# A graph attention stage: node facts two blocks ahead, three product banks, the same-node matrix on VectorE

### Which function is being tuned?

```python
w_m = (efeat @ W_msg + b_msg).reshape(E, 16, 16)
w_a = (efeat @ W_attn + b_attn).reshape(E, 16, 16)
h_src = feat[src][:, :, None]
e1 = w_m * h_src
e2 = w_a * h_src
ex = jnp.exp(e2 - segment_max(e2, dst)[dst])
attn = ex / segment_sum(ex, dst)[dst]
ft = segment_sum(e1 * attn, dst).sum(axis=1)
x = layernorm(x + ft)
# two relational graph convolutions, log_softmax, x = layernorm(x + ...)
```

### What was edited?

SP loads a block's row facts two steps ahead instead of one, and stores the run rows of each block to memory; `run_rows` becomes a ring of three. The same-node matrix is built by VectorE instead of GpSimd. ScalarE copies the sums before the scaled matrix, and makes the record pieces at the end of its step. PE uses three banks instead of two for VectorE's products, three of them made a step ahead, and a fourth ahead of the transposes. Four small matmuls per block that kept the block's first and last run rows are dropped; those rows are fetched from memory after the last block, and the decay between blocks is worked out in another layout. VectorE's multiplication by the exponentials is done in two halves, each with its own signal. In the middle stage VectorE takes over GpSimd's part of the division, and PE sums over features instead of a VectorE reduction.

```diff
-        run = ctx.enter_context(nc.sbuf_tensor("run_rows", [128, CHANNELS], F32))
+        run = ring("run_rows", [128, CHANNELS])
-        vec_ps, act_ps = m.psum[0:2], m.psum[2]
+        vec_ps, act_ps = (m.psum[0], m.psum[1], m.psum[6]), m.psum[2]
...
             def _(sp):
-                    q1, u1, n1 = shifted_by(q, u, 1)
+                    qn, un, nn = shifted_by(q, u, 2)
+                    if is_block(nn):
+                        at_least(sp, shifted, nn - 2)
+                        sp.dma_start(row_facts[un]..., m.row_table[bass.ds(nn, 1), :]...).then_inc(facts_in[un], 16)
...
-                    if is_block(n1):
-                        at_least(sp, shifted, n1 - 2)
-                        sp.dma_start(row_facts[u1]..., m.row_table[bass.ds(n1, 1), :]...).then_inc(facts_in[u1], 16)
+                    if is_block(o1):
+                        sp.wait_ge(run_taken, o1 + 1)
+                        sp.dma_start(m.row_peaks[bass.ds(o1 * 128, 128), :], run[v1][:, :]).then_inc(peaks_out[v1], 16)
...
             def _(pool):
-                    fetch_x(range(u * SLOTS, u * SLOTS + 4))
-                    if is_block(n):
-                        pool.wait_ge(facts_in[u], 16 * q + 16)
-                        at_least(pool, summed, n - 2)
-                        nc.gpsimd.tensor_scalar(same[u][:, :], row_facts[u][:, 1, :], m.own_end[:, n:n + 1], None, ALU.is_equal).then_inc(nodes_marked, 1)
-                    fetch_x(range(u * SLOTS + 4, u * SLOTS + SLOTS))
+                    fetch_x(range(u * SLOTS, u * SLOTS + SLOTS))
...
+                for u in range(RING):
+                    pool.wait_ge(peaks_out[u], 16 * (BLOCKS // RING))
+                pool.indirect_dma_start(first_peak[:, :], None, m.row_peaks, bass.IndirectOffsetOnAxis(m.first_end[:, 0:1], 0)).then_inc(first_in, 16)
+                pool.dma_start(prev_peak[1:BLOCKS, :], m.row_peaks...[0:BLOCKS - 1, 127, :]).then_inc(prev_in, 16)
...
             def _(act):
-                    chunk_low()
...
                     times_source(0)
-                    if is_block(n2):
-                        (edge_ids copy, as below)
                     for i in range(1, NA - 1):
                         times_source(i)
-                    chunk_high()
-                    chunk_mid()
-                    if is_block(n):
-                        (same_first copy, as below)
                     if is_block(o2):
                         act.wait_ge(summed, o2 + 1)
                         at_least(act, out_stored[v2], 16 * p2)
                         a.activation(stored[v2][:, :], sums_ps[:, :], ACT.Copy).then_inc(out_ready, 1)
                     if is_block(n):
+                        act.wait_ge(nodes_marked, n + 1)
+                        at_least(act, summed, n - 2)
+                        a.activation(same_first[u][:, :], same[u][:, :], ACT.Copy, scale=m.lead[:, bass.ds(n, 1)]).then_inc(first_ready, 1)
+                    if is_block(n2):
+                        act.wait_ge(picked, n2 + 1)
+                        a.activation(m.edge_ids[:, bass.ds(n2, 1), :, :]..., ids[u2], ACT.Copy).then_inc(kept, 1)
+                    if is_block(n):
                         act.wait_ge(run_turned, n + 1)
-                        at_least(act, ends_made, n)
-                        a.activation(run[:, :], back_ps, ACT.Copy, scale=m.is_end[:, bass.ds(n, 1)]).then_inc(run_taken, 1)
+                        at_least(act, run_held, n - 2)
+                        at_least(act, peaks_out[u], 16 * q)
+                        a.activation(run[u][:, :], back_ps, ACT.Copy, scale=m.is_end[:, bass.ds(n, 1)]).then_inc(run_taken, 1)
                     times_source(NA - 1)
+                    chunk_low()
+                    chunk_high()
+                    chunk_mid()
...
             def _(pe):
                             if s == 0:
-                                pe.wait_ge(weighed, o + 1)
+                                pe.wait_ge(weighed, 2 * o + 1)
...
+                            if s == SLOTS // 2:
+                                pe.wait_ge(weighed, 2 * o + 2)
...
-                        at_least(pe, vec_made, b * NV + max(i - 1, 0))
-                        t.matmul(made_at(vec_ps[i % 2], VEC_PARTS[i]), ...).then_inc(vec_weights, 1)
+                        at_least(pe, vec_made, b * NV + i - 2)
+                        t.matmul(made_at(vec_ps[i % 3], VEC_PARTS[i]), ...).then_inc(vec_weights, 1)
+                    weigh_for_vec(n, u, 3)
                     if is_block(n1):
                         (eight transposes of codes[u1])
-                    for i in (2, 3):
-                        weigh_for_vec(n, u, i)
+                    weigh_for_vec(n, u, 4)
                     add_slots(v2, o2, [EARLY])
-                    for i in range(4, NV):
-                        weigh_for_vec(n, u, i)
+                    weigh_for_vec(n, u, 5)
                     add_slots(v2, o2, [EARLY + 1])
                     weigh_for_act(0)
-                    add_slots(v2, o2, range(EARLY + 2, SLOTS - 1))
+                    add_slots(v2, o2, range(EARLY + 2, SLOTS))
                     (two transposes of row_peak[u])
-                    add_slots(v2, o2, [SLOTS - 1])
...
-                        t.matmul(run_ps, same[u][:, :], run[:, :], start=True, stop=True).then_inc(run_held, 1)
-                        for h in range(2):
-                            last = t.matmul(ends_ps[:, h, bass.ds(n, 1), :]..., run[:, h * 128:(h + 1) * 128], same[u][:, 0:128:127], start=True, stop=True)
-                        last.then_inc(ends_made, 1)
-                    for i in range(2):
+                        t.matmul(run_ps, same[u][:, :], run[u][:, :], start=True, stop=True).then_inc(run_held, 1)
+                    for i in range(3):
                         weigh_for_vec(n1, u1, i)
                     add_slots(v1, o1, range(0, EARLY))
...
             def _(dve):
                         (products and maxima of block n, copy_predicated of block n + 2)
+                    if is_block(n):
+                        dve.wait_ge(facts_in[u], 16 * q + 16)
+                        at_least(dve, summed, n - 2)
+                        v.tensor_tensor(same[u][:, :], row_facts[u][:, 1, :], m.own_end[:, bass.ds(n, 1)].broadcast_to([128, 128]), ALU.is_equal).then_inc(nodes_marked, 1)
                         (record pieces, scan of block n)
                     if is_block(o1):
-                        dve.wait_ge(raised, 2 * o1 + 2)
-                        v.tensor_tensor(pair[v1][:, :, 1, :], pair[v1][:, :, 1, :], pair[v1][:, :, 0, :], ALU.mult).then_inc(weighed, 1)
+                        for h in range(2):
+                            half = slice(h * (SLOTS // 2), (h + 1) * (SLOTS // 2))
+                            dve.wait_ge(raised, 2 * o1 + h + 1)
+                            v.tensor_tensor(pair[v1][:, half, 1, :], pair[v1][:, half, 1, :], pair[v1][:, half, 0, :], ALU.mult).then_inc(weighed, 1)
...
# middle stage
-                for c in BY_POOL:
-                    (GpSimd multiplies rows[:, part(c), 0:2, :] by inverse)
+                for c in range(PARTS):
+                    pe.wait_ge(divided, c + 1)
+                    for i in range(FEATS):
+                        last = t.matmul(node_sum_ps[:, part(c), :], m.ident[0:NP, 0:NP], rows[:, part(c), 1, i * FEATS:(i + 1) * FEATS], start=(i == 0), stop=(i == FEATS - 1))
+                last.then_inc(node_summed, 1)
...
-                    chain(v.tensor_reduce(node_sum[:, part(c), :], q.rearrange("p b (i o) -> p b o i", o=FEATS), X, ALU.add))
```

More of the change, by code:

```diff
@@ L130, in build @@
         m.records = nc.dram_tensor("records", (ALL_EDGES, RECORD), F32, kind="Internal").ap()
+        m.row_peaks = nc.dram_tensor("row_peaks", (ROWS, CHANNELS), F32, kind="Internal").ap()
         m.row_sums = nc.dram_tensor("row_sums", (ROWS, 4 * 128), F32, kind="Internal").ap()
@@ L147, in build @@
         m.is_end = sb("is_end", [128, BLOCKS])
-        m.ones_col = sb("ones_col", [BLOCKS, 128])
         m.first_end = sb("first_end", [BLOCKS, 1], I32)
-        m.decay = sb("decay", [128, 2, BLOCKS])
+        m.decay = sb("decay", [BLOCKS, CHANNELS])
         m.decay_whole = sb("decay_whole", [128, 2, BLOCKS])
@@ L344, in _ @@
                 chain(nc.gpsimd.memset(m.peak[RING - 1][:, :, 128:129], LOWEST))
-                chain(nc.gpsimd.memset(m.ones_col[:, :], 1.0))
                 chain(nc.gpsimd.iota(id_i[:, :], pattern=[[1, 1]], base=0, channel_multiplier=1))
@@ L551, in attention @@
         same_first = ring("same_node_first", [128, 128])
-        run = ctx.enter_context(nc.sbuf_tensor("run_rows", [128, CHANNELS], F32))
-        begins = ctx.enter_context(nc.sbuf_tensor("chain_begins", [BLOCKS, 2, BLOCKS], F32))
+        run = ring("run_rows", [128, CHANNELS])
+        first_peak = ctx.enter_context(nc.sbuf_tensor("first_peak", [BLOCKS, CHANNELS], F32))
```

(85 more changed lines are left out.)

17 lines of the change are left out of this document (7 added, 10 removed).

### What did one profiled run look like?

How to read it: one execution, slowest core, us unless ns; L and a number is a source line. 1 busy time by engine, 2 the same in 40 slices (tenths; PEclk the granted TensorE clock), 3 DMA queues, 4 the chain that set the end, 5 groups by cost and what they waited for, 6 DMA issues and landing times. The chain is left out here.

```text
span 3156.1 us, 41139 instructions
## 1 busy us (share of the span) xinstructions
PE 2501.4 (79%) x9682; PEld 1211.6 (38%) x9682; DVE 2537.1 (80%) x3595; ACT 2060.8 (65%) x5902; POOL 2104.7 (67%) x1916
## 2 busy tenths in 40 slices
PE   0268888888888888888888962799999559999990
PEld 0133333333333333334444442444444234444440
DVE  7278989888888988989999958588888628888883
ACT  0177878787877877878888822566666236666651
POOL 8688888888888888885333223577777157777743
PEclk9579999999999999999999975899999759999995
DMA  2122232232322322322111122443443023333320
GB/s 74 48 69 79 78 83 74 69 82 79 79 79 78 83 73 70 80 76 79 52 52 58 49 59 67 112 101 99 103 103 97 35 60 91 93 93 93 87 70 18
DMA packets 160182, 238.48 MB, mean 76 GB/s; under 512 B 52469, under 2 KB 108098, under 8 KB 159854
## 3 DMA queue, kind: packets, MB, share of 16 engines
q1 hardware_dynamic: 89364, 178.41, 18.1%
q0 software_dynamic: 70736, 59.17, 10.5%
HBM read 170.08 MB, written 67.14 MB: 75 GB/s over the span
## 5 line engine op out<-in xcount | busy, mean ns | idle before, releaser
L665 POOL DMA_INDIRECT record<-in_x,edge_in x758 | 881.8, 1163 | 218.7 <-issue 205.6
L1568 POOL DMA_INDIRECT got<-projected,message_at x720 | 701.6, 974 | 302.3 <-issue 217.6
L811 PE MATMUL bank<-pair,same_node 128*128 128x512 f32 x1722 | 849.4, 599 | 0.0
L720 ACT ACTIVATE pair<-bank,runs 128x32 f32<-128x32 f32 x3936 | 729.2, 341 | 167.3 <-PE bank L823 165.7
L1601 PE MATMUL bank<-hot,x_parts 128*128 128x512 bf16 x2808 | 661.6, 381 | 36.8 <-ACT hot L1635 36.8
L892 DVE TENSOR_TENSOR pair<-bank,runs 128x512 f32<-128x512 f32 x738 | 474.4, 684 | 90.4 <-PE bank L831 87.0
L1601 PEld LDWEIGHTS bank<-hot,x_parts 128*128 128x128 bf16 x2808 | 276.7, 102 | 388.5 <-issue 131.7
L811 PEld LDWEIGHTS bank<-pair,same_node 128*128 128x128 f32 x1722 | 325.9, 195 | 249.4 <-issue 231.5
L1631 ACT ACTIVATE distance<-layer_facts,minus_line 128x1024 bf16<-128x1024 f16 x312 | 341.0, 1140 | 34.3 <-DMA layer_facts<-fact_table 30.9
L1701 DVE SCALAR_TENSOR_TENSOR typed<-layer_facts,group_no,bank 128x512 f32<-128x512 uint8 x312 | 233.1, 747 | 141.3 <-PE bank L1609 133.8
L936 DVE TENSOR_TENSOR pair<-pair,bank 128x2048 f32<-128x2048 f32 x123 | 280.6, 2281 | 55.5 <-PE bank L867 55.5
(11 more groups left out here) (332 smaller groups left out, 3138.8 us busy)
## 6 DMA issues: line engine op xcount, KB each, us to landing
layer_facts<-fact_table SPq DMA_DIRECT2D x156, 512.0 KB, 3.7
row_sums<-stored SPq DMA_DIRECT2D x123, 256.0 KB, 2.1
records<-record SPq DMA_DIRECT2D x33, 816.0 KB, 3.9
row_facts_at<-row_table SPq DMA_DIRECT2D x123, 128.0 KB, 3.2
record<-in_x,edge_in POOLq DMA_INDIRECT x806
got<-projected,message_at POOLq DMA_INDIRECT x720, 2.5
edge_in<-in_edges SPq DMA_DIRECT2D x33, 216.0 KB, 4.1
inverse_rows<-inverse_table SPq DMA_DIRECT2D x48, 96.0 KB
```

The lines of the kernel that those rows point to most:

```text
L665: pool.indirect_dma_start(m.record[t][:, c, X_AT:X_AT + FEATS], None, d.x, bass.IndirectOffsetOnAxis(m.edge_in[t][:, c, FEATS:FEATS + 1], ...
L720: last = a.activation(pair[u1][:, s, :, f * FEATS:(f + 1) * FEATS], made[:, :, (f - low) * FEATS:(f - low + 1) * FEATS], ACT.Copy, scale=s ...
L811: last = t.matmul(sums_ps[:, :], same_first[v][:, :] if s == 0 else same[v][:, :], pair[v][:, s, :, :].rearrange("p c n -> p (c n)"), star ...
L1568: pool.indirect_dma_start(got[i][:, s, :], None, m.projected[k], bass.IndirectOffsetOnAxis(m.message_at[:, n, s:s + 1], 0)).then_inc(got_i ...
```

### How fast was the old version?

| | us | share of the span |
|---|---|---|
| time, median of 3 runs (3162.83 to 3166.91) | 3164.43 | |
| profiled execution | 3157.86 | |
| its span | 3156.1 | |
| VectorE busy | 2537.1 | 80% |
| PE busy | 2501.4 | 79% |
| GpSimd busy | 2104.7 | 67% |
| ScalarE busy | 2060.8 | 65% |

### Did it help?

The edit saved 2.8% of the run time.

The changed kernel takes 3074.63 us (median of 8 runs, 3070.66 to 3082.82) against 3163.49 us before: a ratio of 0.972, with a 95% interval of 0.9709 to 0.9731, or 89 us less.

The account below looks back on a forecast made before the run. The prediction took GpSimd, with almost no slack in 13.95 us per gather block, as the bound. Saving 0.75 us over 93 to 95 blocks (70 us), less 5 to 10 us of loss, gave about -60 us: 3105 us, range 3060 to 3150.

Parts of the forecast that it names:

- GpSimd falls from 13.9 to about 12.9 us per block: Attention stage, blocks with gathers: moving the same-node matrix to VectorE cuts GpSimd's need from about 13.9 to 12.9 us.
- VectorE then paces the block, with 12.7 us of work and 0.5 us of idle time, 13.2 us in all: Attention stage: VectorE gains 0.30 us for the comparison and 0.17 for the split multiplication; 0.75 us saved per gather block.
- The third bank and the earlier product shrink the wait before VectorE's products: Attention stage: a third bank and a product ahead of the transposes shrink VectorE's wait for PE, about 0.9 us per block.
- Later record pieces on ScalarE shrink VectorE's wait for the held maximum: Attention stage: record pieces moved behind the copy of the run rows shrink VectorE's 0.6 us wait before the subtraction.
- The last 28 or so blocks gain nothing: End of attention stage: VectorE is busy 189.9 of 200 us; 0.47 us of new work uses up 0.6 us idle.
- 5 to 10 us of loss at the end of the stage and in the middle: Peaks through memory at the attention stage's end, and middle-stage sums moved from VectorE to PE: 5 to 10 us lost.
- The way to the other side: PE's f32 sums keep the waits; VectorE's 0.47 us over 123 blocks adds some 58 us, about 3220 us; slower: chance 0.11.

### Why the prediction held for the time, and where its steps missed

The prediction was 3105 us (3060 to 3150), faster; measured were 3074.6 us, against 3163.5 before. The main cause of the gain is the one that it put first: GpSimd paced the blocks that have gathers, and the same-node matrix was too much for it. With the matrix alone put back on GpSimd these blocks (some 92, from the first row maximum to the last gather) took 1275 us, against 1185 with the change and 1299 before. On a variant of the changed kernel in which one of PE's sums was put back and PE's clock was 1.00, the matrix on GpSimd took the time from 3022 to 3124 us, 102 us more, at a clock of 0.95 to 1.00. GpSimd's busy time and gaps then filled 600.5 of 600 us, and the matrix with its gap was 1.19 us of each block: over 92 blocks some 110 us, against 108 measured in that stretch. The move does not bring the whole gain alone: made on the kernel before with nothing else, it gained 34 us, and VectorE's wait for PE's products stayed.

- **GpSimd falls from 13.9 to about 12.9 us per block.** Right that it falls and then waits: the gap ahead of its fetch of records grew from 0.30 to 1.0 us per block. The size was off: with gathers, fetch and the gaps of 0.30 us it takes 12.2 us (9.5 busy, 2.7 in gaps), because the gathers, which the forecast left at 1.18 us each, took 1.00 after the change, while the fetch rose from 0.95 to 1.48.
- **VectorE then paces the block, with 12.7 us of work and 0.5 us of idle time, 13.2 us in all.** The idle time was right: 600 - 573.6 us over 46.6 blocks is 0.57. The work was mis-sized: VectorE's busy time per block stayed at 12.3 us. Taken by their means the two additions were near the estimates, 0.27 us for the comparison (said: 0.30) and 2 x 1.204 - 2.27 = 0.14 for the second half of the multiplication (said: 0.17). But in the trace an operation starts some 0.08 us before the recorded end of the one ahead of it. The comparison moved the next start by 0.19 us (from 1008.96 to 1009.15), and the two halves took 2.33 us together against 2.27, so 0.25 us were added and not 0.47. Six products that follow each other with fewer waits gave back 0.12 (0.62 us of busy time each, against 0.64), and the maxima 0.04. The block took 12.87 us, and the stretch fell by 114 us (103 when both kernels are split at the same block), not 70.
- **The third bank and the earlier product shrink the wait before VectorE's products.** Right: 36.8 to 13.4 us in 600. The matrix alone on the kernel before left that wait at 35.4 us; with two banks and the old order the changed kernel gained nothing (3174 us). With one of PE's sums put back and the clock at 0.99 or above, bank and order are worth 58 us.
- **Later record pieces on ScalarE shrink VectorE's wait for the held maximum.** The step that failed on the mechanism, in the main. That wait came for the most part from the late matrix, which ScalarE needs ahead of the copy of the run rows: it fell from 24.8 to 6.4 us in 600 with the matrix move alone, and was 22.8 us again with the matrix alone back on GpSimd. With the pieces put back early on the changed kernel it was 9.8 us, against 0.4. They cost 108 us there all the same, but before the products and at a clock of 0.88; with the clock at 0.99 they cost 11 us.
- **The last 28 or so blocks gain nothing.** Wrong: the stretch behind the gathers lost 35 us (24 when split at the same block). The forecast counted VectorE's work and left PE's order out. The change moved the last of the eight sums ahead of the transposes of the row maxima, so that PE stands idle 1.1 us per block for the scan; the first sum behind that runs at the lower level of the clock (1060 ns a record against 591), and VectorE waits for products (17.5 us in 200, against 5.2 before). With that one sum put back the clock is 1.00, this stretch takes 374 us against 379 before, and the kernel 3022 us.
- **5 to 10 us of loss at the end of the stage and in the middle.** Measured +1.8 us between the two profiles.
- **The way to the other side** (PE's sums keep VectorE waiting and the new work adds 58 us) did not come about with the third bank. With two banks the wait before the products was 45.6 us in 600 and the kernel took 3174 us, but a part of that was PE's clock, at 0.92 and 0.91: with one of PE's sums put back and the clock at 0.99 or above, two banks took 3080 us.

So a gain of 114 us (103 by block), larger than forecast, met a loss of 35 us (24 by block) that was not foreseen, and the time came out 30 us under the forecast. That it lies within the range is in part luck, as the two misses have opposite signs: with the one sum put back the kernel takes 3022 us, below the range. What each part costs cannot be added up: undone one at a time, the matrix, the banks and the pieces cost 49, 100 and 108 us of a gain of 89, because each also moved PE's clock. In the gather stretch it fell from 0.97 to between 0.88 and 0.92, and behind it it rose from 0.87 to between 0.91 and 0.99. With the last sum put back, and the clock at 0.95 to 1.00, they cost 102, 58 and 11.

That the place of this sum moves the clock is shown; that the length of PE's wait for the scan does it is not. Behind the gathers the clock kept to 0.99 when GpSimd built the matrix and to 0.97 when the pieces were made early, with waits for the scan about as long (16.1 us in 17 blocks and 17.3 in 16, against 16.3 in 15). Why stays open. The halved multiplication, the facts two blocks ahead and the new middle stage were not tried by themselves.

### What carries over to other kernels?

An engine that shows gaps only as long as between two of its own instructions is full, even at 80% busy (GpSimd before the change: 488 us busy and 113 in gaps, of 600), and taking one instruction from it helps until the next engine is full; look for the next engine's waits before summing. When PE's work is reordered, ask what fills each of its waits: a matmul that looks free to move may be the one that keeps the clock up, and the price appears later, as another engine's wait for PE.

### What did the runs show of the hardware?

- PE's clock fell without a long pause. In the blocks behind the gathers (1470 to 1670 us) PE's longest wait was 1.1 us after the change, for the scan; the granted clock was 0.87 against 1.00 before, and the first sum behind that wait took 1060 ns a record in every block, at the lower of the two levels (1.2 GHz), against 591 at the upper (2.4 GHz). The Trainium skill, "TensorE: Matmul & The Clock Gate", section "What's actually happening", says that a monitor sets this clock by how busy PE has been recently. The trace agrees: with one sum of 1.02 us put back so that it runs ahead of the scan's transposes, the longest wait for the scan is 0.3 us and the clock 1.00.
- GpSimd's comparison of 128x128 took 2.52 us before, behind the gathers, where it ran beside VectorE's multiplication of 2.27 us (1607.86 to 1610.38 against 1607.63 to 1609.90 us). With the matrix put back on GpSimd in the changed kernel it took 0.65 us there, where it ended ahead of the multiplication (1615.25 to 1615.91, the multiplication from 1616.14 us). With one of PE's sums put back too it ran beside the two halves again (1604.42 to 1606.92 against 1604.20 to 1606.54 us) and took 2.50 us, so cutting the multiplication in halves did not shorten it. In the middle stage three VectorE operations of 125x1280 took 1.47 to 1.49 us after the change (first fence), and 2.00 to 2.35 us in the mean before, when GpSimd multiplied beside some of them: the same operation took 4.05 us beside GpSimd and 1.49 after it (second fence, from the timeline of before):

```profile
L1348 DVE TENSOR_TENSOR last_rows<-last_rows,inverse 125x1280 f32<-125x1280 f32 x5 | 7.5, 1492 | 0.2
L1350 DVE SCALAR_TENSOR_TENSOR last_rows<-last_rows 125x1280 f32<-125x1280 f32 x5 | 7.5, 1492 | 0.2
L1347 DVE TENSOR_TENSOR last_rows<-last_rows,inverse 125x1280 f32<-125x1280 f32 x5 | 7.4, 1473 | 0.0
```

```profile
1914.70 14.21 POOL L1202 TENSOR_TENSOR last_rows<-last_rows,inverse 125x1280 f32<-125x1280 f32 x4
1915.17 4.05 DVE L1347 SCALAR_TENSOR_TENSOR last_rows<-last_rows 125x1280 f32<-125x1280 f32 x1
1930.30 1.49 DVE L1347 SCALAR_TENSOR_TENSOR last_rows<-last_rows 125x1280 f32<-125x1280 f32 x1
```

The Trainium skill, "SBUF — State Buffer", section "SBUF: two separate sides", says that a VectorE operation with two inputs in SBUF and a GpSimd operation that reads SBUF take one shared pair of ports as an exclusive lock, so that the later of the two waits. Both observations agree with that.
